# Attention preparation of one core: norms on VectorE but for the power, value bias and the three-part split of queries and keys on TensorE

**Profiler page.** One profiled execution on the slowest core, in us unless ns is written; L12 is line 12 of the kernel. 1 busy time (PEld: TensorE's weight loads), 2 busy tenths in 40 slices (PEclk: granted clock), 3 DMA queues, 4 the chain that ended last, 5 costly groups with the idle time before them and its releaser, 6 DMA issues.

```text
span 1661.6 us, 25733 instructions
## 1 busy us (share of the span) xinstructions
PE 1354.2 (81%) x9017; PEld 702.1 (42%) x9017; DVE 1172.1 (71%) x1765; ACT 940.2 (57%) x1957; POOL 560.3 (34%) x966
## 2 busy tenths in 40 slices
PE   3299856549999999999999988349986788997787
PEld 2299743121111111111111123249975565665576
DVE  5322415949999999999999934524348996888995
ACT  1044322138888888888888875114444446664462
POOL 4772735660000001000000022573456745343211
PEclk9999977569999999999999997569997899998898
DMA  7187732210000110001001000348861000000000
GB/s 237 70 249 236 224 103 80 75 59 31 27 27 27 29 40 26 25 26 40 24 24 40 11 7 5 114 131 259 251 187 32 20 1 1 2 2 2 1 26 26
DMA packets 97457, 116.22 MB, mean 70 GB/s; under 512 B 14369, under 2 KB 76513, under 8 KB 97105
## 3 DMA queue, kind: packets, MB, share of 16 engines
q1 hardware_dynamic: 64112, 85.72, 17.3%
q0 software_dynamic: 8192, 16.79, 3.2%
q10 hardware_dynamic: 25024, 12.06, 2.5%
HBM read 82.28 MB, written 35.26 MB: 71 GB/s over the span
## 4 chain that ended last, share of the span: by engine, by line
PE 56%; DVE 14%; POOL 13%; issue 9%; ACT 6%; DMA 2%; SPq 0%; ACTq 0%; POOLq 0%; DVEq 0%
PE PS L1032 15%; PE PS L1020 11%; PE PS L568 6%; PE PS L1009 6%; POOL came L487 5%; DVE neg_half L1167 4%; ACT probs L1108 3%; PE PS L580 3%; PE PS L1629 3%; POOL slots_x L472 2%; PE PS L1717 2%; PE PS L1727 2%; DVE x L501 1%; PE PS L1660 1%; POOL qk_all L1545 1%
## 5 line engine op out<-in xcount | busy, mean ns | idle before, releaser
L1167 DVE TENSOR_REDUCE neg_half<-PS 128x2 f32<-128x1024 f32 x512 | 601.4, 1220 | 60.6 <-PE PS L1009 45.8
L1108 ACT ACTIVATE probs<-PS 128x512 f32<-128x512 f32 x1024 | 528.9, 603 | 115.1 <-PE PS L1020 114.0
L1020 PE MATMUL PS<-qk_all 51*128 51x512 bf16 x1024 | 280.0, 388 | 22.9 <-ACT probs L1108 17.3
L1032 PE MATMUL PS<-probs,Vg 128*32 128x512 f32 x2048 | 276.9, 613 | 0.0
L713 DVE TENSOR_TENSOR shared<-shared,PS 128x512 f32<-128x512 f32 x92 | 62.8, 686 | 230.3 <-PE PS L568 204.5
L1009 PE MATMUL PS<-qk_all 48*128 48x512 bf16 x1024 | 198.9, 399 | 28.7 <-DVE neg_half L1167 26.4
L1020 PEld LDWEIGHTS PS<-qk_all 51*128 51x128 bf16 x1024 | 71.6, 93 | 344.3 <-ACT probs L1108 324.9
L568 PE MATMUL PS<-slotsT,w_ring 128*128 128x256 f32 x736 | 178.3, 386 | 0.0
L487 POOL DMA_INDIRECT came<-slots_y,place x128 | 128.8, 1006 | 118.4 <-DMA slots_y<-slots_out 81.1
L472 POOL DMA_INDIRECT slots_x<-tokens_all,place x128 | 125.2, 978 | 52.4 <-issue 38.1
L568 PEld LDWEIGHTS PS<-slotsT,w_ring 128*128 128x128 f32 x736 | 135.8, 195 | 15.2
(11 more groups left out here) (217 smaller groups left out, 1848.4 us busy)
## 6 DMA issues: line engine op xcount, KB each, us to landing
w_ring<-in_w_experts SPq DMA_DIRECT2D x92, 384.0 KB, 3.7
slots_in<-slots_x SPq DMA_DIRECT2D x92, 128.0 KB
slots_y<-slots_out ACTq DMA_DIRECT2D x92, 128.0 KB, 3.6
split<-qk_all SPq DMA_DIRECT2D x16, 384.0 KB, 3.3
qk_all<-split SPq DMA_DIRECT2D x64, 96.0 KB
qk_all<-split SPq DMA_DIRECT2D x64, 64.0 KB
slots_x<-tokens_all,place POOLq DMA_INDIRECT x128, 2.2
came<-slots_y,place POOLq DMA_INDIRECT x128
```

The source lines that it names most:

```text
L1020: pe.matmul(bank(RING_AT + use % RING), qs[rows, slot, 1, pair, kt * P:(kt + 1) * P], qs[rows, slot, 0, pair, half * GW:(half + 1) * GW], ...
L1032: last = pe.matmul(bank(7)[j * 32:(j + 1) * 32, :], Vg[:, r % 2, kt, j, :], probs[:, n % 2, j, :], start=(kt == 0), stop=(kt == BT - 1))
L1108: act.activation(probs[:, n % 2, STRIPS * strip + pair, :], bank(RING_AT + use % RING), ACT.Exp, scale=ATT_SCALE).then_inc(s["exped"], 1)
L1167: dve.tensor_reduce(neg_half[m % 2][:, i % 2, :, at], bank(use_bank(i, m), 2).rearrange("p (s w) -> p s w", s=STRIPS), AX.X, ALU.max, nega ...
```

**Old kernel.**

| what | value |
|---|---|
| median of 3 runs | 1666.97 us (1666.13 to 1667.41) |
| the profiled execution: its time, its span | 1663.72 us, 1661.6 us |
| busy: TensorE, VectorE, ScalarE, GpSimd | 81%, 71%, 57%, 34% |
| first expert tiles start | 82 us |
| first attention maximum starts | 269.8 us |
| second attention turn starts | 371.5 us |
| granted TensorE clock, 100 to 180 us | 1.00 |
| granted TensorE clock, 260 to 380 us, in stretches of 20 us | 0.71, 0.50, 0.59, 0.59, 0.59, 0.64 |

**Task.**

```python
def _layernorm(x, axis=-1, eps=1e-05):
    m = jnp.mean(x, axis=axis, keepdims=True)
    v = jnp.var(x, axis=axis, keepdims=True)
    return (x - m) / jnp.sqrt(v + eps)
...
        # expert block: 8 experts, two chosen per token
        for e in range(E):
            h = jax.nn.silu(x @ w_gate[e].T) * (x @ w_up[e].T)
            out = out + dense_w[:, e:e + 1] * (h @ w_down[e].T)
...
        # attention block: 16 heads of 8
        qkv = (x @ w_qkv.T + b_qkv).reshape(b, n, 3, H, D).transpose(2, 0, 3, 1, 4)
        q, k, v = (qkv[0], qkv[1], qkv[2])
        attn = jnp.einsum('bhnd,bhmd->bhnm', q, k) * SCALE
        attn = jax.nn.softmax(attn, axis=-1)
        out = jnp.einsum('bhnm,bhmd->bhnd', attn, v)
```

**Modification.** The mean and the variance of a group are taken by VectorE (bn_aggr and an addition of epsilon), and GpSimd takes the power -1/2 alone; this holds for the norms ahead of both expert blocks and of attention. The value bias becomes a product of a row of ones and the bias row, accumulated ahead of the value product. Parts two and three of queries and keys are found by projecting again into a bank and adding the product of minus the identity and the parts found so far; ScalarE rounds the bank to bf16 with the bias each time. The constant DIVIDED is 0, so this holds for all groups, and prep_rest and prep_third on VectorE are not called. One group takes five steps, of which two neighbouring groups share a tile; groups 4 to 7 follow in the same order behind. The gathers on GpSimd are cut in two around the power, and the additions in both expert blocks stand two tiles later (ADD_AT 7 for 5). Steps of the feed-forward block beside the second expert block start again at tile 12, not 9.

```diff
         wqkv = sb("wqkv", [P, 3 * C])
@@ -150,6 +150,7 @@
         b_v = sb("b_v", [P, C])
         b_proj = sb("b_proj", [P, C])
         ident_b = sb("ident_b", [P, P], BF16)
+        minus_ident_b = sb("minus_ident_b", [P, P], BF16)
 
 
...
@@ -309,20 +310,34 @@
                    ALU.pow).then_inc(ln["rstd"], 1)
             pool.wait_ge(ln["rstd"], n * GROUPS + g + count)
 
+        def ln_scale(dve, n, g, count=1):
+            tiles = slice(g * GT, (g + count) * GT)
+            dve.wait_ge(ln["stats"], n * GROUPS + g + count)
+            for t in range(tiles.start, tiles.stop):
+                last = dve.bn_aggr(aggr[:, t, :], stats[:, t, :])
+            last.then_inc(ln["aggr"], count)
+            dve.wait_ge(ln["aggr"], n * GROUPS + g + count)
+            dve.tensor_scalar(aggr[:, tiles, 1], aggr[:, tiles, 1], LN_EPS, None, ALU.add).then_inc(ln["variance"], count)
+
+        def ln_power(pool, n, g, count=1):
+            tiles = slice(g * GT, (g + count) * GT)
+            pool.wait_ge(ln["variance"], n * GROUPS + g + count)
+            pool.tensor_tensor(rstd[:, tiles], aggr[:, tiles, 1], minus_half[:, tiles], ALU.pow).then_inc(ln["rstd"], count)
+
         def normalise(dve, dst, n, g, done):
 
             t = g * GT
             dve.wait_ge(ln["rstd"], n * GROUPS + g + 1)
             for j in range(GT):
-                last = dve.tensor_scalar(dst[:, j * P:(j + 1) * P], x[:, t + j, :], mean[:, bass.ds(t + j, 1)],
-                                         rstd[:, bass.ds(t + j, 1)], ALU.subtract, ALU.mult)
+                last = dve.tensor_scalar(dst[:, j * P:(j + 1) * P], x[:, t + j, :], aggr[:, t + j, 0:1],
+                                         rstd[:, t + j:t + j + 1], ALU.subtract, ALU.mult)
             last.then_inc(done, 1)
 
 
         HEAD_GROUPS = PART_GROUPS
         TURNED, LOGITS = {0: (6, 7), 2: (2, 2)}, {0: (4, 5), 2: (3, 3)}
         COUNTS = {0: 5, 2: 3}
-        PREP_AT, ADD_AT = 8, 5
+        PREP_AT, ADD_AT, BESIDE_AT, PREP_STEPS = 8, 7, 12, 5
 
         def groups_before(n):
...
                 pool.wait_ge(ld["ones"], STRIPS)
                 pool.wait_ge(ld["ident"], 16)
                 pool.tensor_copy(ident_b[:, :], ident[:, :]).then_inc(ld["ident_b"], 1)
-                pool.wait_ge(ld["att"], 80)
-            moe_gather(pool, n, 0)
-            moe_gather(pool, n, 1)
-            ln_finish(pool, n + 1, 0)
-            moe_gather(pool, n, 2)
-            ln_finish(pool, n + 1, 1)
-            moe_gather(pool, n, 3)
-            ln_finish(pool, n + 1, 2)
             if n == 0:
-                prep_bias(pool, 0)
-                prep_rest(pool, 0)
-                prep_third(pool, 0)
-            ln_finish(pool, n + 1, 3)
-            if n == 0:
-                for p in (1, 2):
-                    prep_bias(pool, p)
-                    prep_rest(pool, p)
-                    prep_third(pool, p)
+                moe_gather(pool, 0, 0)
+                for g in range(1, PART_GROUPS):
+                    moe_gather(pool, 0, g, 0, 3)
+                    ln_power(pool, 1, g - 1)
+                    moe_gather(pool, 0, g, 3, GT)
+                ln_power(pool, 1, PART_GROUPS - 1)
+            else:
+                moe_gather(pool, 2, 0)
+                moe_gather(pool, 2, 1)
+                ln_finish(pool, 3, 0)
+                moe_gather(pool, 2, 2)
+                ln_finish(pool, 3, 1)
+                moe_gather(pool, 2, 3)
+                ln_finish(pool, 3, 2)
+                ln_finish(pool, 3, 3)
 
         def moe_dve(dve, chain, n, beside=iter(())):
...
@@ -713,16 +732,17 @@
                 dve.tensor_tensor(h[:, k % 2, :], sg[:, k % 2, :], bank(4 + k % 2), ALU.mult).then_inc(s["h"], 1)
 
             if n == 0:
+                ln_scale(dve, 0, 0, 2)
                 for g in range(2):
                     moe_tokens(dve, 0, g)
                 dve.wait_ge(ld["x_second"], 16)
                 for g in range(2, HEAD_GROUPS):
                     ln_stats(dve, g)
-                dve.wait_ge(ld["x_rest"], 16)
-                for g in range(HEAD_GROUPS, GROUPS):
-                    ln_stats(dve, g)
+                ln_scale(dve, 0, 2, 2)
                 for g in range(2, HEAD_GROUPS):
                     moe_tokens(dve, 0, g)
+                dve.wait_ge(ld["ident"], 16)
+                dve.tensor_scalar(minus_ident_b[:, :], ident[:, :], -1.0, None, ALU.mult).then_inc(ld["minus_ident_b"], 1)
                 for g in range(HEAD_GROUPS):
                     moe_scores(dve, 0, g)
                 dve.wait_ge(ld["small"], 48)
@@ -736,7 +756,14 @@
                     att_add(dve, g, g)
                     dve.wait_ge(att["added"], g + 1)
                     ln_stats(dve, g)
+                    ln_scale(dve, 2, g)
                 dve.memset(wgu_raw[64:P, (GU_TILES - 1) * P:GU_TILES * P], 0.0).then_inc(fw["zero"], 1)
+            if n == 0:
+                dve.wait_ge(ld["x_rest"], 16)
+                for g in range(HEAD_GROUPS, GROUPS):
+                    ln_stats(dve, g)
+                ln_scale(dve, 0, HEAD_GROUPS, 2)
+                ln_scale(dve, 0, HEAD_GROUPS + 2, 2)
             for g in range(HEAD_GROUPS, GROUPS):
                 moe_tokens(dve, n, g)
...
@@ -754,29 +781,43 @@
                     moe_add(dve, n, (at - ADD_AT) // 4)
                 if n == 0 and at >= PREP_AT and (at - PREP_AT) % 4 == 0:
                     prep_tokens(dve, (at - PREP_AT) // 4)
-                if n == 2 and (i < PART_TILES - 3 or at > PREP_AT):
+                if n == 0:
+                    for p, step in prep_steps_at(at):
...
-
-            p, step = divmod(at - PREP_AT, 4)
-            if not 0 <= p < BESIDE:
-                return
-            if step == 0 and p > 0:
-                prep_v_copy(act, p - 1)
-                prep_first(act, p - 1)
-            if step == 1 and p > 0:
-                prep_second(act, p - 1)
-            if step == 2:
+            if n == 0:
+                for at in range(PART_TILES, PREP_AT + 4 * BESIDE + 1):
+                    for p, step in prep_steps_at(at):
+                        prep_dve(dve, p, step)
+
+        def prep_steps_at(at):
+
+            return [(p, at - PREP_AT - 4 * p) for p in range(BESIDE) if 0 <= at - PREP_AT - 4 * p < PREP_STEPS]
+
+        def prep_pe(pe, p, step):
+            if step == 0:
+                prep_transposes(pe, p)
+            if step == 1:
+                prep_qk(pe, p)
+            if p >= DIVIDED and step in (2, 3):
+                prep_less(pe, p, step - 1)
+            if step == (3 if p < DIVIDED else 4):
+                prep_v(pe, p)
+
+        def prep_act(act, p, step):
+            if step == 0:
                 prep_copy(act, p)
-            if step == 3:
-                prep_evacuate(act, p)
+            if step in (1, 2) or p >= DIVIDED and step == 3:
+                prep_part(act, p, step - 1)
+            if step == (3 if p < DIVIDED else 4):
+                prep_v_copy(act, p)
+
+        def prep_dve(dve, p, step):
+            if step == 2 and p < DIVIDED:
+                prep_rest(dve, p)
+            if step == 3 and p < DIVIDED:
+                prep_third(dve, p)
 
 
...
@@ -808,35 +849,63 @@
         def use_bank(i, use):
             return 2 * (NUMBER[i, use] % 2)
 
-        BESIDE = 4
-        LATE_PREP = {8: (4, 0), 9: (4, 1), 10: (4, 2), 13: (5, 0), 14: (5, 1), 15: (5, 2)}
-        LATE_ADDS, LATE_TOKENS = {5: 4, 10: 5, 14: 6}, {7: 4, 12: 5, 15: 6}
+        BESIDE, DIVIDED = 4, 0
+        LATE_PREP = {6 + 4 * k + step: [] for k in range(3) for step in range(PREP_STEPS)}
+        for k in range(3):
+            for step in range(PREP_STEPS):
+                LATE_PREP[6 + 4 * k + step].append((BESIDE + k, step))
+        LATE_ADDS = {6: 4, 10: 5, 14: 6}
 
         def prep_tokens(dve, p):
             wait(dve, att["xT_ps"], p - 1)
...
+
+        def prep_free(pe, p, k):
+
+            if p < DIVIDED:
+                wait(pe, att["rest"], 2 * p + k + 1)
+            else:
+                pe.wait_ge(att["late2"], 2 * (p - DIVIDED) + k + 1)
+
         def prep_transposes(pe, p):
             s = att
             pe.wait_ge(s["xn"], p + 1)
-            wait(pe, s["qkf_half"], 2 * p)
+            if p > 0:
+                prep_free(pe, p - 1, 1)
             for j in range(GT):
...
 
         def prep_qk(pe, p):
             s = att
+            if p == 0:
+                pe.wait_ge(ld["att"], 80)
             pe.wait_ge(s["xTf"], p + 1)
             wait(pe, s["v_raw"], p)
-            pe.matmul(bank(7), wqkv[:, 0:C], xTf[:, p % 2, :], start=True, stop=True).then_inc(s["q_ps"], 1)
-            pe.matmul(bank(6), wqkv[:, C:2 * C], xTf[:, p % 2, :], start=True, stop=True).then_inc(s["k_ps"], 1)
+            for k in range(2):
+                pe.matmul(bank(7 - k), wqkv[:, k * C:(k + 1) * C], xTf[:, p % 2, :], start=True, stop=True).then_inc(s["qk_ps"], 1)
+
+        def prep_less(pe, p, part):
+
+            s, u = att, p % 2
```

(144 more changed lines are left out.)

63 lines of the change are left out of this document (26 added, 37 removed).

**Outcome.** Run time stayed within half a per cent, down by 0.45%.

The changed kernel took 1660.43 us (median of 4 runs, 1657.3 to 1661.51), the kernel before 1667.19 us beside it: a ratio of 0.9955, 95% interval 0.9938 to 0.9973. That is 7 us faster, where 30 us were forecast, and outside the forecast range of 1620 to 1654 us. Run again on another chip, the same two kernels stood at 0.9982 (0.9968 to 0.9995). The profiled execution of the changed kernel has a span of 1655.5 us, against 1661.6 us before: 6.1 us less.

What follows compares the result with a forecast made beforehand. GpSimd's queue was taken to hold up the first expert stage and attention's start, TensorE binding that stage afterwards. Terms: minus 25 (first maxima), minus 6 (first turn), minus 2 (second expert stage), plus 3; minus 30 us to 1637 us, range 1620 to 1654.

Steps and rivals of the forecast that it cites:

- the direction: Whole kernel: claimed faster than before, chance 0.93; same 0.02, slower 0.05.
- Where the first maximum would come: End of first expert stage: attention maxima start near 245 us instead of 269.8 us, minus 25 us.
- Shorter norms start the tiles some 3 us earlier: Start of first expert stage: shorter norms let its tiles begin some 3 us earlier.
- Part two starts at 144 us: First expert stage: part two starts at 144 us, with tiles at 2.84 us each on TensorE.
- A group costs 8.6 us: TensorE at full clock, per token group: transposes 0.45, three rounds 5.1, subtractions 1.3, values with bias 1.7 us.
- Nothing waits: First expert stage, part two: 23 tiles and four groups end near 244 us, with no term for waits.
- The first attention turn: First turn: 78 us to the last group's statistics, then 17 us of serial steps against 22; minus 6 us together.
- The second expert block: Second expert stage: two GpSimd norms between scatters shrink, minus 2 us.
- 3 us of general loss: Whole kernel: more norm work on VectorE and the clock give back about 3 us.
- The way to end slower: TensorE at half clock from 240 us on, eight groups at 17 us delaying tiles and maxima; near 1675 us; slower 0.05.
- The 1.9 us for one product at half clock: TensorE at half clock: one product takes 1.9 us, so a group costs some 17 us.

**Why the prediction was wrong.**

The change made the kernel 7 us faster (1667.2 to 1660.4 us; 0.9955, and 0.9982 on another chip), and 30 us were forecast. The main cause is that TensorE was close behind GpSimd as the bound of the first expert stage: it got 44 us more work, nearly all of it before 380 us, and became the bound, and the first scatter moved back by 6.4 us besides. With the scatter put right alone the first maximum came at 260.7 us, so that the relief of GpSimd was worth some 9 us there, not 25. Up to the last attention maximum (962.4 us in both profiles) the change gained nothing. What it gained comes from a side edit: the additions in the second expert block stand two tiles later, so that VectorE no longer waits 5.8 us for gathers. Given to the kernel before alone, that edit made 0.9956; taken out of the changed kernel, it left 1.0021. That the direction was right is luck: the prediction doesn't name this edit, and without it the changed kernel isn't faster than the one before.

**Where the first maximum would come.** The forecast was 245 us, 25 us earlier than before; it came at 268.0 us. Four terms of that sum were off, together by 25 us, 2 us more than the miss:
- *Shorter norms start the tiles some 3 us earlier.* This step failed outright. The places for the first scatter were indeed ready 1.6 us earlier (35.7 for 37.3 us), but the statistics of the second half of the tokens now stand behind the routing on VectorE, and GpSimd has their powers ahead of the first scatter in its queue. The scatter moved from 38.2 to 44.6 us. With only these statistics put back ahead of the routing the scatter came at 36.8 us, the first maximum at 260.7 us and the time at 0.9913. The diff showed the move; I priced the work and not the place in the queue. It is worth 9.4 us.
- *Part two starts at 144 us.* The tile rate of 2.84 us was right, but in the kernel before the first product of the first tile starts at 84.2 us, not 82 (at 82 us stand its transposes), and its last ends at 90.6 us, 6.4 us later and not 2.84: 6 us that a multiplication of 23 tiles by 2.84 us from 82 us leaves out. In the changed kernel the first product of part two came at 157.4 us.
- *A group costs 8.6 us.* It costs 10.2 us at full clock. Rounds and subtractions were right within 0.1 us; the value step was put at 1.7 us and takes 3.33 us, since value products that alternate with one-row bias products take 0.42 us each, while four of them alone take 0.9 us. Four groups make it 6.5 us. With the value bias put through the output projection once, and so without the narrow products, the kernel took 1642.1 us (0.9877).
- *Nothing waits.* The sum had no term for waits of TensorE, which waited 3.3 us for the first group's tokens.

**The first attention turn.** The forecast was 78 us to the statistics of the last group and then 17 us of serial steps, 95 us where the kernel before takes 79.7 and 22. It took 82.2 and 21.1 us, 103.3 us together: no gain at all. VectorE's work was priced rightly at some 70 us (68.1 us busy). But the turn is bound neither by it nor by TensorE's work, but by a loop: two maxima, then the addition, variance, power and tokens of a group (8.6 us on VectorE and GpSimd, in which TensorE waits 4.7 to 7.7 us), then 12.2 us of transposes, projections and scores in TensorE's queue, for which the next maxima wait. The additions of the first three late groups stand 20.8 us apart. And the serial steps hold more than the last group: behind its tokens TensorE first finished the group before, and then took 12.8 us for the last one's projections and values. TensorE's wait for tokens, 17.7 us in this turn, fell to 0.4 us when the tokens were taken apart from the additions, and the way from the first maximum to the second turn fell from 102.1 to 95.9 us.

**The second expert block.** The shorter norms between the scatters were put at 2 us and gave 5.0 us (first scatter to first expert product: 52.5 us before, 47.5 us after, and 47.7 us in the kernel before with the new norms alone). The end of attention gave 4 us of that back, as was allowed for in 3 us of general loss. Whether the norms there are the cause stays open: moving the variances behind the tokens did not shorten it, and the same stretch took 72.4 us in the kernel before and 75.2 us in that kernel with nothing changed but additions in the second expert block, against 76.4 us in the changed kernel; in all fifteen profiles of kernels with the new norms it took 74.8 to 81.3 us. The gain of the later additions was not in the sum at all.

**The way to end slower** that was named, TensorE at half clock in front of everything, did not come: its granted clock was 1.00 from 200 to 260 us and 0.76 from 300 to 360 us, where its added work stands, and 0.50 only from 280 to 300 us, where it had little but scores for the maxima. With rest and third part of all groups on VectorE, and so less work for TensorE, the clock was 0.52 to 0.57 from 300 to 340 us, and that kernel (1655.6 us) was slower than the one with only the first four groups there (1648.2 us). It also had the value step earlier in TensorE's queue and a wait for VectorE's part, so the share of the clock isn't shown. The 1.9 us for one product at half clock aren't in the rows that the forecast points to (a mean of 1.07 us for each of its two instructions, so 2.1 us); no part of the sum hangs on it.

**What to carry to other kernels.**

When work is moved off an engine, ask two things of each stage: how far behind it the next engine stands, and what now waits in a queue behind an operand that arrives later; here a few microseconds of statistics behind a routing held up a scatter by 6 us. When a queue holds steps of two loops, keep what one engine makes for another a step ahead of its use: in this kernel with its other bounds relieved that saved 16 us. With the statistics ahead of the routing, no narrow bias products and two parts of four groups on VectorE besides, a gain of 7 us became one of 46 us. Test side edits alone, for the gain may be theirs.

**What the runs showed of the hardware.**

- One-row f32 products of 128 columns that alternate with 128-row ones take 0.42 us each where the granted clock is 1.00 and 0.72 us in a stretch where it is 0.57; four 128-row products in a row take 0.9 us. One product of one row and 512 columns takes 1.05 us, one of 128 rows 0.86 us.
- Less work on TensorE can go with a lower clock: between 300 and 340 us its granted clock was 0.76 with the repeated projections (busy 16 of 20 us) and 0.52 to 0.57 without them (busy 10 to 12), and 1.00 between 300 and 320 us in the kernel of 1616.8 us, which has early statistics, no bias products, two parts of four groups on VectorE, and a group's tokens taken apart from its addition. The missing wait for tokens isn't enough for that: with the tokens taken apart alone the clock stayed at 0.76 there. The Trainium skill ("TensorE: Matmul & The Clock Gate", section "HAM oscillation — how this bites in real kernels") describes waits between groups of products that throw the clock back again and again; its waits are for transfers, those here for VectorE. The rows agree in kind; the levels are those of this trace.
- The same kernel differs from run to run by where the clock falls: the first maximum of the kernel after came at 268.0 and 270.4 us in two profiles. Differences of 3 us here need several runs.
- GpSimd's power of 128x4 values takes 1.04 us, that of 128x8 values 1.64 us; the variance of a group by VectorE takes 0.38 us.
